# Mixture of experts: gate weights repeated over partitions by DMA, second biases in one bf16 product

### What is the reference?

```python
def _L0_ffn_ref(x, gate_w, gate_b, w1, b1, w2, b2):
    E, H, K = (8, 256, 2)
    xf = x.reshape(b * t, c)
    logits = xf @ gate_w + gate_b
    probs = jax.nn.softmax(logits, axis=-1)
    gates, expert_idx = jax.lax.top_k(probs, K)
    h = jax.nn.relu(jnp.einsum('nc,ech->neh', xf, w1) + b1)
    expert_out = jnp.einsum('neh,ehc->nec', h, w2) + b2
    onehot = jax.nn.one_hot(expert_idx, E, dtype=xf.dtype)
    weights = jnp.einsum('nk,nke->ne', gates, onehot)
    out = jnp.einsum('ne,nec->nc', weights, expert_out)
    return out.reshape(b, t, c)
...
    x = x + _L0_attn_a_ref(_layernorm(x, axis=-1), ...)
    x = x + _L0_ffn_ref(_layernorm(x, axis=-1), ...)
    x = x + _L0_attn_b_ref(_layernorm(x, axis=-1), ...)
    x = x + _L0_ffn_ref(_layernorm(x, axis=-1), ...)
    ...
```

### What does the change do?

For chunks 1 to 3 the turned gate weights are copied whole (float32, 8 rows) to SBUF, stored to a scratch tensor in the chip's memory, and each expert's row of 512 weights is loaded back over all 128 partitions, into one of four buffers of 128x512; VectorE multiplies by that buffer in place of the PSUM bank. Chunk 0 keeps the product with the 0/1 matrix. The three bf16 parts of the weights are laid out anew in `part`, several times over, beside three bf16 parts of the second biases (made once in `prepare`, on GpSimd), so that one bf16 product of depth 96 gives the weighted biases. The turns of chunks 1 to 3 come after experts 0, 1 and 3 of chunk 0 in place of 1, 3 and 5.

```diff
...
 LN_EPS, RMS_EPS, BN_EPS = 1e-5, 1e-6, 1e-5
 
 W_STEP, W_ROWS = 32, 96
+B2_ROWS = ((0, 3), (1, 2), (2, 1))
+WHOLE = slice(3 * E, 4 * E)
 SPLITS = 7
 
 
...
     e.dma_start(raw.small[NS:2 * NS, 3, :], t["L1_attn_b_W_C"]).then_inc(raw.small_loaded, 16)
     for r, name in ((32, "L1_attn_a_time_first"), (64, "L1_attn_a_time_decay")):
         e.dma_start(raw.by_head[r:r + 1, :], t[name].rearrange("h a -> a h")).then_inc(raw.small_loaded, 16)
-    for s in range(0, W_ROWS, W_STEP):
-        e.dma_start(k.b2[s:s + E, :], t["L0_ffn_b2"]).then_inc(raw.rest_loaded, 16)
+    for group, places in B2_ROWS:
+        for part in range(places):
+            s = group * W_STEP + part * E
+            e.dma_start(k.b2[s:s + E, :], t["L0_ffn_b2"]).then_inc(raw.rest_loaded, 16)
+
+
+REST = 5 + sum(places for _, places in B2_ROWS)
 
 
 class Raw:
...
     ctx, sb, sem = phase(nc, k)
     with ctx:
         keysT = sb("keysT", [128, 2, PH * NK])
+        b2_part, b2_step = sb("b2_part", [W_ROWS, D], BF16), sem("b2_step")
         packed, copied, copied_act, fold, spread, multiplied = sem("packed"), sem("copied"), sem("copied_act"), sem("fold"), sem("spread"), sem("multiplied")
         sources = [[raw.keys[:, h, p, :] for p in range(2) for h in range(2)],
                    [raw.w[:, j, :] for j in range(4)],
...
                 for r in (32, 64):
                     e.tensor_copy(raw.small[r:r + 1, 3, :].rearrange("o (h d) -> o h d", h=HEADS),
                                   along(raw.by_head[r:r + 1, :], HD)).then_inc(spread, 1)
+                e.wait_ge(spread, 2)
+                e.wait_ge(raw.rest_loaded, 16 * REST)
+                for group in range(3):
+                    rows = slice(group * W_STEP, (group + 1) * W_STEP)
+                    e.tensor_copy(b2_part[:, :], k.b2[:, :]).then_inc(b2_step, 1)
+                    e.wait_ge(b2_step, 3 * group + 1)
+                    e.tensor_copy(k.b2_parts[rows, :], b2_part[rows, :]).then_inc(b2_step, 1)
+                    e.wait_ge(b2_step, 3 * group + 2)
+                    e.tensor_tensor(k.b2[:, :], k.b2[:, :], b2_part[:, :], ALU.subtract).then_inc(b2_step, 1)
+                    e.wait_ge(b2_step, 3 * group + 3)
 
             @block.tensor
             def _(e):
...
 
             @block.sync
             def _(e):
-                e.wait_ge(raw.rest_loaded, 16 * 8)
+                e.wait_ge(raw.rest_loaded, 16 * REST)
 
 
 def store(nc, k, out):
...
 
 
 
+SPREAD = 4
+
+
 def mixture(nc, k):
 
 
...
         wts = sb("wts", [128, NT, E])
         part16 = sb("part16", [128, 2, NT, E], BF16)
         part = sb("part", [128, NT, W_ROWS])
-        partT, partT16 = sb("partT", [W_ROWS, N]), sb("partT16", [W_ROWS, N], BF16)
+        partT16, whole = sb("partT16", [W_ROWS, N], BF16), sb("whole", [W_STEP, N])
+        kept = nc.dram_tensor(f"gate_weights_{k.stage}", (E, N), F32, kind="Internal").ap()
+        everywhere = sb("everywhere", [128, SPREAD, CW])
+        weights_kept = [sem(f"weights_kept{c}") for c in range(NC)]
+        spread_loaded = [sem(f"spread_loaded{x}") for x in range(SPREAD)]
         pick = sb("pick", [W_ROWS, E, 128], BF16)
         gate = sb("gate", [E, N])
         gate_mm, gate_out = sem("gate_mm"), sem("gate_out")
...
         JT = E * HT
         AHEAD = E - 1
         W0, GATE, SUM, TURN = 4, 6, 6, 7
-        TURN_AT = {1: 1, 3: 2, 5: 3}
+        TURN_AT = {0: 1, 1: 2, 3: 3}
 
         def wait(e, s, v):
             if not (isinstance(v, int) and v <= 0):
...
                 for s in range(3):
                     e.wait_ge(zeroed, s + 2)
                     e.affine_select(out=pick[:, :, :], in_=pick[:, :, :], compare_op=ALU.not_equal, fill=1.0,
-                                    base=-W_STEP * s, pattern=[[-1, E], [0, 128]], channel_multiplier=1)\
+                                    base=-E * s, pattern=[[-1, E], [0, 128]], channel_multiplier=1)\
                         .then_inc(zeroed, 1)
                 e.wait_ge(zeroed, 5)
+
+            @block.sync
+            def _(e):
+
+                def keep(c):
+                    e.wait_ge(turned_dve, c)
+                    e.dma_start(kept[:, chunk(c)], whole[WHOLE, chunk(c)]).then_inc(weights_kept[c], 16)
+
+                def load(c, x):
+                    e.wait_ge(weights_kept[c], 16)
+                    wait(e, hw_ready, (c * E + x - SPREAD + 1) * HT if (c - 1) * E + x >= SPREAD else 0)
+                    e.dma_start(everywhere[:, x % SPREAD, :], kept[x:x + 1, chunk(c)].broadcast_to([128, CW])).then_inc(spread_loaded[x % SPREAD], 16)
+
+                keep(1)
+                for x in range(SPREAD):
+                    load(1, x)
+                for c in range(2, NC):
+                    keep(c)
+                for c in range(1, NC):
+                    for x in range(SPREAD if c == 1 else 0, E):
+                        load(c, x)
 
             @block.tensor
             def _(e):
...
                 def turn(c):
 
                     wait(e, turned_act, c)
-                    wait(e, turned_dve, c)
+                    wait(e, turned_dve, c - 1)
                     for q in range(4):
                         mm = e.transpose(k.bank[TURN][0:W_ROWS, q * 128:(q + 1) * 128], part[:, 4 * c + q, :], k.ident[:, :])
                     mm.then_inc(turned, 1)
 
                 def spread(c, x):
 
-                    wait(e, hw_ready, (c * E + x - 1) * HT)
-                    e.matmul(k.bank[W0 + x % 2][:, :], pick[:, x, :], partT16[:, bass.ds(c * CW, CW)],
+                    wait(e, hw_ready, (x - 1) * HT)
+                    e.matmul(k.bank[W0 + x % 2][:, :], pick[:, x, :], partT16[:, chunk(c)],
                              start=True, stop=True).then_inc(w_mm, 1)
 
                 def second(c, x):
 
                     if x == 0:
                         wait(e, x_done, c)
-                        e.matmul(k.bank[SUM][:, :], k.b2[:, :], partT[:, bass.ds(c * CW, CW)], start=True, stop=False)
+                        e.matmul(k.bank[SUM][:, :], k.b2_parts[:, :], partT16[:, bass.ds(c * CW, CW)], start=True, stop=False)
                     for s in range(HT):
                         wait(e, hh_ready, c * JT + x * HT + s + 1)
                         wait(e, hl_ready, c * JT + x * HT + s + 1)
...
                 e.wait_ge(turned_act, 1)
                 spread(0, 0)
                 spread(0, 1)
-                e.wait_ge(turned_dve, 1)
 
                 def body(c):
                     end = isinstance(c, int) and c == NC - 1
...
                             turn(TURN_AT[x])
                         if x == E - 2 and first_chunk(c):
                             e.wait_ge(turned_act, NC)
-                            e.wait_ge(turned_dve, NC)
-                        if not (end and x + 2 >= E):
-                            spread(c + (x + 2) // E, (x + 2) % E)
+                        if first_chunk(c) and x + 2 < E:
+                            spread(c, x + 2)
                         second(c, x)
                 every_chunk(e, body)
 
...
 
                 e.wait_ge(g, n + 5)
                 e.wait_ge(zeroed, 1)
+                e.tensor_copy(part[:, :, WHOLE], wts[:, :, :]).then_inc(g, 1)
+                e.wait_ge(g, n + 6)
                 for s in range(3):
-                    dst = part[:, :, s * W_STEP:s * W_STEP + E]
+                    copies = 3 - s
+                    dst = part[:, :, :].rearrange("p t (a b) -> p t a b", b=W_STEP)[:, :, 0:copies, s * E:(s + 1) * E]
                     if s < 2:
                         e.tensor_copy(part16[:, s, :, :], wts[:, :, :]).then_inc(split, 1)
                         e.wait_ge(split, 3 * s + 1)
-                        e.tensor_copy(dst, part16[:, s, :, :]).then_inc(split, 1)
+                        e.tensor_copy(dst, part16[:, s, :, :].unsqueeze(2).broadcast_to([128, NT, copies, E])).then_inc(split, 1)
                         e.tensor_tensor(wts[:, :, :], wts[:, :, :], part16[:, s, :, :], ALU.subtract).then_inc(split, 1)
                         e.wait_ge(split, 3 * s + 3)
                     else:
-                        e.tensor_copy(dst, wts[:, :, :]).then_inc(split, 1)
+                        e.tensor_copy(dst[:, :, 0, :], wts[:, :, :]).then_inc(split, 1)
 
                 def turned_in(c):
                     e.wait_ge(turned_act, c + 1)
-                    e.tensor_copy(partT[:, chunk(c)], k.bank[TURN][0:W_ROWS, :]).then_inc(turned_dve, 1)
-
-                turned_in(0)
+                    e.tensor_copy(whole[:, chunk(c)], k.bank[TURN][0:W_STEP, :]).then_inc(turned_dve, 1)
 
                 def add(c):
                     e.wait_ge(expert_done, (c + 1) * E)
...
 
                 def body(c):
                     for x in range(E):
-                        wait(e, w_mm, c * E + x + 1)
+                        if first_chunk(c):
+                            e.wait_ge(w_mm, x + 1)
+                            w = k.bank[W0 + x % 2][:, :]
+                        else:
```

(6 more changed lines are left out.)

### What does the profiler show before the change?

The page is one execution under the profiler, slowest core; times in us unless marked ns, Lnnn a source line. Parts: engine busy times, 40 slices in busy tenths (PEclk is TensorE's granted clock), DMA queues, the critical chain, the costliest instruction groups (busy, mean ns, idle before and its releaser), DMA issues. The chain is left out here.

```text
span 1237.2 us, 21914 instructions
## 1 busy us (share of the span) xinstructions
PE 970.0 (78%) x7033; PEld 595.7 (48%) x7033; DVE 959.5 (78%) x3476; ACT 741.7 (60%) x1191; POOL 334.3 (27%) x507
## 2 busy tenths in 40 slices
PE   6799985789888999745588878868777756888876
PEld 3357752234334676311267667723222224777665
DVE  4578886876635788594999999539999779999983
ACT  4487756144467777533666776555665556767663
POOL 1100005000001000034244343325656533334431
PEclk9999996598899999876788998987988977899988
DMA  8000004323100000000000000000000000000001
GB/s 215 2 1 1 1 0 110 83 42 53 29 2 1 1 1 1 1 0 0 2 2 2 2 2 2 2 1 0 1 1 1 1 1 2 2 2 2 2 2 35
DMA packets 29353, 18.71 MB, mean 15 GB/s; under 512 B 2859, under 2 KB 28220, under 8 KB 29244
## 3 DMA queue, kind: packets, MB, share of 16 engines
q1 hardware_dynamic: 26072, 14.74, 5.7%
q10 hardware_dynamic: 3172, 2.62, 0.7%
HBM read 12.96 MB, written 4.19 MB: 14 GB/s over the span
## 5 line engine op out<-in xcount | busy, mean ns | idle before, releaser
L1805 PEld LDWEIGHTS psum<-paired,onehot 128*64 128x64 f16 x2048 | 119.8, 208 | 32.1 <-DVE onehot L2208 20.1
L1805 PE MATMUL psum<-paired,onehot 128*64 128x64 f16 x2048 | 123.1, 288 | 13.4 <-ACT paired L1930 8.4
L992 ACT ACTIVATE P<-psum 128x1024 f32<-128x1024 f32 x64 | 65.5, 1024 | 95.9 <-PE psum L1039 95.9
L1142 DVE TENSOR_REDUCE m<-psum 128x2 f32<-128x512 f32 x128 | 82.0, 685 | 25.0 <-PE psum L1018 21.9
L670 ACT ACTIVATE h<-psum,smallT 128x512 f32<-128x512 f32 x128 | 84.6, 686 | 26.8 <-PE psum L135 26.4
L782 DVE TENSOR_TENSOR hl<-h,hh 128x512 fp32r<-128x512 f32 x128 | 82.8, 688 | 22.0 <-ACT hh L678 18.9
L1435 POOL TENSOR_TENSOR Bu<-Bs,dtu 128x512 f32<-128x512 f32 x64 | 82.1, 1288 | 59.9 <-ACT Bs L1539 50.2
L678 ACT ACTIVATE hh<-h 128x512 fp32r<-128x512 f32 x128 | 75.8, 627 | 30.6 <-DVE h L777 30.3
L2075 POOL TENSOR_TENSOR WG<-WG,G 128x512 f32<-128x512 f32 x64 | 79.8, 1268 | 39.5 <-ACT WG L1947 29.5
L2137 DVE FIND_INDEX8 topi<-tops,sims 128x8 uint32<-128x32 f32 x512 | 85.4, 190 | 0.0
L1649 DVE TENSOR_TENSOR_SCAN h<-psum,Bu 128x512 f32<-128x512 f32 x64 | 77.8, 1215 | 6.7 <-ACT psum L1545 4.6
(11 more groups left out here) (307 smaller groups left out, 2277.2 us busy)
## 6 DMA issues: line engine op xcount, KB each, us to landing
slots<-attention_parts SPq DMA_DIRECT2D x32, 96.0 KB
attention_parts<-parts ACTq DMA_DIRECT2D x18, 128.0 KB, 3.8
slots<-attention_parts SPq DMA_DIRECT2D x32, 64.0 KB
xin<-in_L_attn_a_x_dram SPq DMA_DIRECT2D x4, 256.0 KB, 4.4
w<-in_L_ffn_w_dram SPq DMA_DIRECT2D x1, 1024.0 KB, 5.9
key_out<-in_L_ffn_key_out_dram SPq DMA_DIRECT2D x2, 512.0 KB
slots<-attention_parts SPq DMA_DIRECT2D x32, 32.0 KB
out_dram<-xout SPq DMA_DIRECT2D x4, 256.0 KB, 2.9
```

What stands on the lines that cost most here:

```text
L1142: e.tensor_reduce(m[:, g // 8, h:h + 2], k.bank[g % 2].rearrange("p (a t) -> p a t", a=2), AX.X, ALU.max)\
L1805: mm = e.matmul(k.psum[h * LOW:(h + 1) * LOW, O0 + 2 * q + i // 8, i % 8 * 4 * HI:(i % 8 + 1) * 4 * HI], onehot[:, a, :, n], paired[:, :, ...
```

### How long did it take before?

| what | value |
|---|---|
| time, median of 3 runs | 1240.08 us |
| the profiled execution | 1239.06 us |
| its span | 1237.2 us |
| TensorE matmul (PE) busy | 970.0 us, 78% |
| VectorE (DVE) busy | 959.5 us, 78% |
| ScalarE (ACT) busy | 741.7 us, 60% |
| GpSimd (POOL) busy | 334.3 us, 27% |
| first mixture, experts of chunk 0 | from 84.0 to 110.6 us |
| chunks 1 and 2 | from 110.6 to 160.6 us |
| chunk 3 | from 160.6 to 184.5 us |
| granted TensorE clock from 84 to 184.5 us | 1.00 of full speed |

### What happened to the run time?

Faster: a run takes 0.92% less time than it did.

The changed kernel takes 1230.7 us, the median of 4 runs (1228.03 to 1230.93), against 1241.62 us for the kernel before, the median of 4 runs (1239.1 to 1243.95). The ratio is 0.9908, with a 95% interval from 0.9881 to 0.9934. So it is faster, by about 11 us or 0.9%.

What follows compares the result with a forecast made beforehand. It took TensorE to bound the mixtures' middle chunks; 3.7 + 1.8 + 0.5 + 0.3 - 0.7 = 5.6 us per mixture, 11 us for two, a little lost to waits, gave 1230 us, range 1225 to 1236.

Steps and rivals of the forecast that it cites:

- The step of thirteen products: Middle chunks: TensorE's thirteen products of 0.23 us make an expert's 2.99 us; twelve would take 2.76 us, VectorE's 2.57 us not taking over.
- The gain of 3.7 us in the middle chunks: Chunks 1 and 2: without the repeating product, 0.23 us x 8 experts x 2 chunks saves 3.7 us per mixture.
- The bias product, 1.8 us: Chunks 0 to 2: one bf16 product for the second biases saves about 0.6 us in each, 1.8 us per mixture.
- Chunk 0: First chunk: saves about 0.6 us by the bias product and 0.5 us by two products no longer issued for chunk 1.
- The cost of 0.7 us before the first turn: Before the first turn: one more VectorE copy and two wider ones, for which TensorE waits, cost 0.7 us per mixture.
- The last chunk, bound by VectorE: Chunk 3: gives perhaps 0.3 us at its start, per mixture.
- The late repeats, the way to slower: 24 experts per mixture: loads that do not overlap make each take 4.4 us, not 2.99, about 1308 us in all; thought unlikely.

### Why was the prediction right?

**The main cause.** The middle chunks of the mixture (1 and 2) were bound by TensorE, and the change took one of its thirteen products per expert away, the one that repeats the gate weights over the partitions. In the kernel before TensorE never paused there: from one repeating product to the next, over thirteen products, it took 2.98 us.

```profile
152.01 0.39 PE L615 MATMUL psum<-partT,pick 96*128 x1
...
154.99 0.39 PE L615 MATMUL psum<-partT,pick 96*128 x1
```

The step of an expert, from one subtraction of VectorE to that of the next expert, went from 2.99 us to 2.77 us. With the product put back into the changed kernel, its result read by nobody, the step was 2.99 us again and a mixture took 101.97 us in place of 99.03 us. So 2.94 us of the 5.00 us that the change takes from the first mixture hang on this product, the largest single part. That VectorE reads SBUF in place of PSUM does not matter: with the product put back VectorE still read SBUF, and the step was the old one; VectorE's multiplication takes 683 ns from the loaded buffer and took 681 ns from PSUM.

**The time.** 1230 us was forecast, with 1225 to 1236 us as the range, and 1230.7 us was measured. The terms of the forecast added up to 5.6 us less per mixture, and 5.00 and 4.83 us were measured. It came out well partly by luck. The middle chunks gained 3.66 us in place of the 4.9 us forecast for them (3.7 for the repeating product, 1.2 for the product that adds the second biases), chunk 0 gained 1.43 us in place of 1.1 us through a part of the change that had no term (the moved turns), and the start cost 0.46 us in place of 0.7 us. And the time came within 0.7 us of the forecast, although the times of the kernel before alone lie between 1239.1 and 1243.95 us.

**The step of thirteen products, right.** The forecast took thirteen products of 0.23 us for the 2.99 us of the kernel before and twelve, 2.76 us, for the changed one, and 2.77 us was measured. VectorE, with 2.57 us of work, did not take over.

**The gain of 3.7 us in the middle chunks, too large.** It multiplied 0.23 us by 8 experts and 2 chunks. In fact chunks 1 and 2 lost 1.32 and 1.33 us when the product was put back, 2.65 us in all. About 0.5 us per chunk is missing, and it stands at the start of a chunk: the bias product must wait until VectorE has added the sum of the chunk before, since both use one PSUM bank. TensorE now comes there sooner, and waits 0.89 us, where before the change it waited 0.49 and 0.33 us (the products at 113.43 and 114.15 us, and at 138.75 and 139.31 us, are 0.72 and 0.56 us apart in place of 0.23 us). Timeline of TensorE in the kernel before, where chunk 2 begins:

```profile
138.75 0.39 PE L615 MATMUL psum<-partT,pick 96*128 x1
139.31 1.10 PE L622 MATMUL psum<-partT,b 96*128 x2 [0.17 <-DVE xT L769]
...
140.48 0.40 PE L135 MATMUL psum<-hl,w2h 128*128 128x512 f32 x1
```

The length of a chunk of the changed kernel can be added up: 12 x 8 slots of 0.229 us, the mean distance in chunk 2, are 21.98 us, the bias product 0.30 us, the wait 0.89 us, together 23.17 us; chunk 2 measured 23.16 us. With another bank for the sum of chunk 1 the wait of chunk 1 was gone, and the chunk took 22.32 us in place of 23.25 us.

**The bias product, 1.8 us, right in size.** The forecast was that the float32 product of the weighted biases, made one bf16 product, would save 0.6 us in each of the chunks 0 to 2. With the float32 product put back the mixture was 1.86 us longer, but 0.81 and 0.84 us of that lay in chunks 1 and 2 and only 0.19 us in chunk 0, where VectorE sets the pace (its steps there are 2.58 to 2.59 us where no turn comes, its own work is 2.57 us). In the kernel before a float32 product of 512 columns took 0.94 us of TensorE (from its start at 139.31 us to 140.48 us for the second product behind it, less one slot of 0.23 us), about four slots. The Trainium skill, in "FP8 and Floating Point Precision", section "TensorE Precision Notes", says that true FP32 makes four passes through the array; this row agrees. In the changed kernel with the float32 product put back it was 1.13 us by the same measure, nearer to five slots, against 0.30 us for the bf16 product.

**Chunk 0, nearly right for a wrong reason.** The forecast gave it 1.1 us, from the bias product and from the two products that it no longer issues for chunk 1. It became 1.43 us shorter. But with the repeating products put back into the changed kernel it stayed at 25.14 us, so those two were worth nothing, and the bias product was worth 0.19 us. The cause is a line of the diff that the prediction did not price: the turns, TensorE's transposes of a chunk's gate weights, moved from experts 1, 3 and 5 to experts 0, 1 and 3 of chunk 0. In the kernel before, with this line alone changed, chunk 0 went from 26.57 to 25.16 us, because VectorE waited for a turned chunk twice, 2.1 us in all, in place of three times, 3.8 us.

**The cost of 0.7 us before the first turn, somewhat too large.** The forecast charged it for one more copy and two wider ones of VectorE. The chain from the weights to the first multiplication grew from 4.36 to 4.82 us, 0.46 us. The last chunk, bound by VectorE, gained 0.37 us, where 0.3 us was forecast.

**The late repeats, the way to slower, did not happen.** The forecast feared 1308 us if the loads came one after another at 4.4 us each. The 256 KB loads landed after 3.1 us in the median, 7.2 us at most, and VectorE's waits in chunks 1 to 3 (2.7 us for ScalarE, 3.8 us for TensorE) name no load.

**What adds up and what does not.** The parts are not independent. Undone one at a time from the changed kernel, the product costs 2.94 us, the bias 1.86 us and the turns 2.74 us (about 1.5 us of that, by an estimate from the distances of the products, from a fall of the clock), more than the 5.00 us. One after the other, from the kernel before, the moved turns bring 1.08 us, the bias product and the new layout 0.98 us net, the repeating product 2.94 us. How much of the whole kernel's 11.4 us lies outside the mixtures cannot be settled: the rest of the program varied by more than 10 us between profiled executions of nearly the same code, on several chips (1027.7 to 1038.4 us).

### What carries over to other kernels?

Count the products of one step in TensorE's order, and compare their number times the distance of two starts with the measured step: where they agree, a product taken away was worth one distance here, until the next wait that is tied to another engine. Look for that wait before adding the gain up over a chunk: an accumulator bank shared by two chunks took back about 0.5 of 1.8 us here, and a second bank for it brought 0.9 us in the chunk that got it. Price every line of a diff, the reordered ones too, and judge a small change by its stage in the trace, not by the whole time, where the rest of the program varies by as much as the change is worth.

### What was not expected of the hardware?

TensorE's clock fell inside the mixture when it had little to do for a short while. With the turns back at their old places in the changed kernel, TensorE issued four products from 87.08 to 89.73 us, with waits of 1.17 and 0.28 us between them, and from about 90.3 us the granted clock was 0.51 for 3.4 us, that is 1.2 in place of 2.4 GHz; the 512-column products came 0.43 us apart in place of 0.23 us. It happened in both mixtures, at the same place. In the kernel before, with its longer float32 bias product there, and in the changed kernel, with a turn there, the clock stayed at 1.00 throughout the mixture. The Trainium skill, in "TensorE: Matmul & The Clock Gate", section "Wait — 56ns, not 53.3ns?", gives 426.7 ns for the distance of 512-column products at 1.2 GHz, and this trace agrees with 0.43 us; for 2.4 GHz it gives 215.7 ns, and the rows here show 0.23 us; where the two differ the measurement decides. So a lighter step came with a lower clock here, and the place of other TensorE work mattered by more than its own time: a turn is 0.6 us of TensorE, the fall cost about 1.5 us by the estimate from the distances. That the sparse stretch caused the fall was not tried by itself.
